# Two heads to a group of 32 rows in queries and keys, with the mask on the keys

## The diff under test

A group of 32 rows holds two heads of 16 in place of one head twice. Queries and keys are 256 columns each: heads 0 to 7 in the first 128, and heads 8 to 11, twice, in the second. For the scores of one head the keys' other 16 rows are zeroed by a mask. Keys in SBUF keep three groups of 128: the first two are the same 128 columns under two masks, written by one broadcast tensor_tensor, the third is written by a tensor_scalar under a mask that differs by half of the partitions. The heads' order changes, and the projection's rows are laid out to match. The weight tile shrinks from 1152 to 896 columns.

```diff
+QW = 2 * P
+HEAD = (0, 2, 4, 6, 1, 3, 5, 7, 8, 10, 9, 11)
-        AC = 2 * QC + D + D
+        AC = 2 * QW + D + D
-        q_sb = sb("q_sb", [P, 2, QC], F32)
+        q_sb = sb("q_sb", [P, 2, QW], F32)
...
-                    act_e.activation(q_sb[:, n % 2, :], bank[:, Q_BANK, 0:QC], ACT.Copy,
-                                     scale=low_heads[:, :]).then_inc(s_q, 1)
+                    act_e.activation(q_sb[:, n % 2, :], bank[:, Q_BANK, 0:QW], ACT.Copy,
+                                     scale=UN * SCORE).then_inc(s_q, 1)
...
+            dve.tensor_scalar(masks[:, 1:2], low_heads_i[:, :], UN / HD, None, ALU.mult).then_inc(s_dconst, 1)
+            dve.tensor_scalar(masks[:, 0:1], low_heads_i[:, :], -UN / HD, UN, ALU.mult, ALU.add).then_inc(s_dconst, 1)
...
-                    dve.tensor_scalar(k_sb[:, n % 2, :], bank[:, T_BANK, 0:QC], UN, None, ALU.mult).then_inc(s_k, 1)
+                    dve.tensor_tensor(k_sb[:, n % 2, 0:QW].rearrange("p (c k) -> p c k", c=2),
+                                      bank[:, T_BANK, 0:P].unsqueeze(1).broadcast_to([P, 2, P]),
+                                      masks[:, 0:2].unsqueeze(2).broadcast_to([P, 2, P]), ALU.mult).then_inc(s_k, 1)
+                    dve.tensor_scalar(k_sb[:, n % 2, QW:], bank[:, T_BANK, P:QW], masks[:, 2:3], None,
+                                      ALU.mult).then_inc(s_k, 1)
...
                     for c in range(CH):
                         cols = slice(c * P, (c + 1) * P)
+                        of = c // 2 * P
...
-                            ins = pe.matmul(bank[:, r, cols], q_sb[rows, n % 2, cols], k_sb[rows, n % 2, cols],
+                            ins = pe.matmul(bank[:, r, cols], q_sb[rows, n % 2, of:of + P], k_sb[rows, n % 2, cols],
...
             def heads_of(base_col, b, done):
-                for c in range(CH):
+                for c in range(2):
...
-                                            v_sb[:, n % 2, RG * c + r, :], probs_t[:, r, c, :],
+                                            v_sb[:, n % 2, HEAD[RG * c + r], :], probs_t[:, r, c, :],
```

More of the change, by code:

```diff
@@ L90, in build @@
         low_heads_i = sb("low_heads_i", [P, 1], I32)
-        low_heads = sb("low_heads", [P, 1], F32)
+        masks = sb("masks", [P, CH], F32)
         minus_half = sb("minus_half", [P, 3], F32)
@@ L485, in _ @@
             act_e.wait_ge(s_warm, 1)
-            act_e.wait_ge(s_dconst, 1)
             def piece_hi(n):
@@ L615, in _ @@
             dve.wait_ge(s_v, 1)
-            dve.tensor_scalar(low_heads[:, :], low_heads_i[:, :], UN * SCORE / HD, None, ALU.mult).then_inc(s_dconst, 1)
+            dve.tensor_scalar(masks[:, 1:2], low_heads_i[:, :], UN / HD, None, ALU.mult).then_inc(s_dconst, 1)
+            dve.tensor_scalar(masks[:, 0:1], low_heads_i[:, :], -UN / HD, UN, ALU.mult, ALU.add).then_inc(s_dconst, 1)
+            dve.wait_ge(s_dconst, 2)
+            for c in range(2):
+                rows = slice(c * (P // 2), (c + 1) * (P // 2))
+                dve.tensor_copy(masks[rows, 2:3], masks[rows, c:c + 1]).then_inc(s_dconst, 1)
+            dve.wait_ge(s_dconst, 4)
             dve.memset(mv[:, :, :, :].rearrange("p a m c -> p (a m c)"), 1.0).then_inc(s_zero, 1)
@@ L822, in body @@
                 if i == -2:
-                    split_lo(0, 2 * QC)
-                    split_mix(0, 2 * QC)
+                    split_lo(0, 2 * QW)
+                    split_mix(0, 2 * QW)
                 maxima(i + 1, 0)
@@ L828, in body @@
                 if i == -2:
-                    split_lo(2 * QC, AC)
-                    split_mix(2 * QC, AC)
+                    split_lo(2 * QW, AC)
+                    split_mix(2 * QW, AC)
                 if i in (-1, 0, 1):
@@ L1063, in scores @@
                     pe.wait_ge(s_q, n + 1)
-                    pe.wait_ge(s_k, n + 1)
+                    pe.wait_ge(s_k, 2 * (n + 1))
                     for r in range(RG):
@@ L1095, in embedded_t @@
                     if first:
-                        upto(pe, s_k, clip(n, NT))
+                        upto(pe, s_k, 2 * clip(n, NT))
                         upto(pe, s_Tlo, n)
@@ L1107, in attended_t @@
                     if first:
-                        upto(pe, s_k, clip(n + 3, NT))
+                        upto(pe, s_k, 2 * clip(n + 3, NT))
                         upto(pe, s_Tlo, n + 3)
@@ L1144, in keys_of @@
                         pe.wait_ge(s_wsplit, 2)
-                    heads_of(QC, T_BANK, s_K)
+                    heads_of(QW, T_BANK, s_K)
             def queries_of(n):
@@ L1170, in values_of @@
                     if within(m, NT):
-                        hi, lo, mix = parts(2 * QC, D)
+                        hi, lo, mix = parts(2 * QW, D)
                         ins = five(bank[:, V_BANK, 0:D],
@@ L1177, in values_of @@
                             pe.wait_ge(s_bias, 9)
-                        hi, lo, mix = parts(2 * QC + D, D)
+                        hi, lo, mix = parts(2 * QW + D, D)
                         to = bank[:, V_BANK, D:2 * D]
@@ L1318 @@
     w = a["L0_attn_w_qkv"].T
-    twice = [np.repeat(w[:, n * D:(n + 1) * D].reshape(D, HEADS, 1, HD), 2, axis=2).reshape(D, QC)
-             for n in range(2)]
-    laid["wqkvp"] = halves(np.concatenate(twice + [w[:, 2 * D:], a["L0_attn_w_proj"].T], axis=1))
+    twice = [np.concatenate([w[:, n * D:(n + 1) * D], w[:, n * D + P:(n + 1) * D]], axis=1) for n in range(2)]
+    proj = a["L0_attn_w_proj"].T.reshape(HEADS, HD, D)[list(HEAD)].reshape(D, D)
+    laid["wqkvp"] = halves(np.concatenate(twice + [w[:, 2 * D:], proj], axis=1))
     wr = np.concatenate([a["L0_ffn_Wsc"], a["L0_ffn_Wsu"]], axis=1)
```

## The program it belongs to

```python
h = layer_norm(word_emb[ids] + pos_emb + type_emb) * gamma + beta     # 16 sequences x 128 tokens x 192
qkv = einsum('bsd,ed->bse', norm(h), w_qkv).reshape(b, s, 3, 12, 16)   # 12 heads of 16
scores = einsum('bhqe,bhke->bhqk', q, k) * 16 ** -0.5
h = h + softmax(scores) @ v @ w_proj.T + b_proj
out = h + expert_mix(norm(h))     # 4 common experts, then 4 unique ones for the dropped tokens
```

## Baseline

| what | value |
| --- | --- |
| profiled execution's own time | 337.46 us |
| its span | 335.4 us |
| busy in the span: PE, DVE, ACT, POOL | 80%, 65%, 57%, 58% |
| scores (L1071) begin on the chain at | 63.57, 78.94, 94.31, 109.69, 117.22, 124.74, 132.27 us |
| DVE busy, 60 to 130 us, by slices of 10 us | 8.55, 8.38, 9.69, 8.69, 8.90, 9.17, 8.34 us |
| ACT busy in the same slices | 9.56, 8.49, 8.39, 9.56, 8.61, 8.58, 9.56 us |

### Its profile

One profiled execution on the slowest core, in us unless ns is written; L12 is line 12 of the kernel. 1 busy time (PEld: TensorE's weight loads), 2 busy tenths in 40 slices (PEclk: granted clock), 3 DMA queues, 4 the chain that ended last, 5 costly groups with the idle time before them and its releaser, 6 DMA issues.

```text
span 335.4 us, 9950 instructions
## 1 busy us (share of the span) xinstructions
PE 268.9 (80%) x3518; PEld 247.9 (74%) x3518; DVE 217.7 (65%) x633; ACT 191.1 (57%) x584; POOL 193.8 (58%) x208
## 2 busy tenths in 40 slices
PE   0066888999999999975118999988998999999950
PEld 0055677888888888754007999978997999999940
DVE  1657999898988977662755877796664444444310
ACT  1217887989898988960205444553774555455510
POOL 5788548677878545245025455574665666664350
PEclk9999999999999999996557999997999999999995
DMA  3761004422613031314603133335452224341000
GB/s 95 235 263 38 15 26 132 115 73 81 205 43 112 29 109 44 106 32 116 235 16 96 29 58 51 59 40 139 98 109 45 49 44 59 53 56 18 2 1 0
DMA packets 18432, 26.21 MB, mean 78 GB/s; under 512 B 6704, under 2 KB 14608, under 8 KB 18384
## 3 DMA queue, kind: packets, MB, share of 16 engines
q1 hardware_dynamic: 11088, 17.29, 16.3%
q0 software_dynamic: 7296, 8.28, 13.6%
HBM read 19.65 MB, written 7.01 MB: 79 GB/s over the span
## 4 chain that ended last, share of the span: by engine, by line
PE 55%; DVE 12%; POOL 10%; ACT 8%; issue 7%; DMA 4%; DVEq 0%; POOLq 0%; ACTq 0%
PE bank L1048 20%; PE bank L1287 19%; ACT probs L512 5%; POOL xn L383 3%; DMA h<-in_word,ids_sb 3%; PE bank L1071 3%; PE bank L1042 3%; PE bank L1089 3%; POOL rstd L375 2%; PE bank L1043 2%; DVE negmax L789 2%; POOL xn L392 2%; POOL h L358 2%; DVE t_lo L730 1%; DVE stage L927 1%
## 5 line engine op out<-in xcount | busy, mean ns | idle before, releaser
L461 POOL DMA_INDIRECT out<-y,idx_out x34 | 55.7, 1638 | 52.8 <-DVE y L1002 50.8
L1287 PE MATMUL bank<-e,stage 128*128 x408 | 74.5, 333 | 0.8 <-DVE yb L998 0.8
L599 ACT ACTIVATE stage<-bank,b_sb 128x128 f32<-128x128 f32 x204 | 57.1, 368 | 25.9 <-PE bank L1048 25.5
L1287 PEld LDWEIGHTS bank<-e,stage 128*128 128x128 f32 x408 | 66.3, 192 | 1.0 <-issue 1.0
L1048 PE MATMUL bank<-xg_hi,w 128*128 128x128 f16 x612 | 62.7, 223 | 0.0
L1048 PE MATMUL bank<-xg_lo,w 128*128 128x128 f16 x408 | 60.7, 223 | 0.0
L512 ACT ACTIVATE probs<-bank,negmax 128x128 f32<-128x128 f32 x192 | 53.7, 408 | 5.0 <-DVE negmax L789 4.9
L1048 PEld LDWEIGHTS bank<-xg_hi,w 128*128 128x128 f16 x612 | 53.3, 100 | 0.4
L449 POOL DMA_INDIRECT xg<-xrows,idx_in x34 | 35.9, 1056 | 26.5 <-DVE idx_in L940 16.5
L998 DVE TENSOR_TENSOR yb<-bank,b_sb 128x192 f32<-128x192 f32 x34 | 12.2, 358 | 54.1 <-PE bank L1287 49.4
L579 ACT ACTIVATE xg_hi<-bank 128x256 f16<-128x256 f32 x34 | 13.1, 384 | 56.8 <-PE bank L1043 56.8
(11 more groups left out here) (201 smaller groups left out, 654.4 us busy)
## 6 DMA issues: line engine op xcount, KB each, us to landing
w_f<-in_wexp SPq DMA_DIRECT2D x8, 768.0 KB, 4.5
e<-in_wexp SPq DMA_DIRECT2D x8, 576.0 KB, 4.5
out<-h SPq DMA_DIRECT2D x16, 96.0 KB, 1.7
xrows<-xn SPq DMA_DIRECT2D x16, 96.0 KB, 1.7
stage<-in_wqkvp SPq DMA_DIRECT2D x2, 576.0 KB, 4.2
b_sb<-in_b SPq DMA_DIRECT2D x1, 768.0 KB, 4.5
xg<-xrows,idx_in POOLq DMA_INDIRECT x34, 3.2
out<-y,idx_out POOLq DMA_INDIRECT x34, 3.6
```

The source lines that it names most:

```text
L461: pool.indirect_dma_start(out=out, out_offset=bass.IndirectOffsetOnAxis(ap=idx_out[:, o:o + 1], axis=0), in_=y[:, o % YB, :], in_offset=No ...
L599: ins = act_e.activation(act[:, par, f * P:(f + 1) * P], bank[:, 2 * par + half, (f % 3) * P:(f % 3 + 1) * P], ACT.Gelu, bias=b1_sb[:, ds( ...
L1287: ins = pe.matmul(to, act[:, 1 - par, c * P:(c + 1) * P], wide(e_2[:, ds(found[o], 1), c * D:(c + 1) * D]), start=(c == 0), stop=(c == FC ...
```

## Measured

The kernel needs nearly the same time, 0.48% less.

The kernel after took 336.17 us (median of 20 runs, 334.91 to 337.08), the kernel before 337.53 us (20 runs, 336.80 to 338.62): a ratio of 0.9952, 95% interval 0.9940 to 0.9963. It is faster by 1.4 us, 0.5%, where 3.3 us were forecast.

The account below looks back on a forecast made before the run. The attention loop's bound differs by stretch: rounds through GpSimd's second norm from 48 to 109 us, TensorE with keys and queries after. Gains 0.8 + 1.5 + 1.0 = 3.3 us, from 337.0 to 333.7 us, range 329.5 to 337.2.

Parts of the forecast that it names:

- The late steps: Attention loop from 109 us on: TensorE bounds; of 0.56 us removed matmuls, 0.35 to 0.4 counts per step, four steps, 1.5 us.
- The next limit: From 109 us on: ScalarE (exponentials, queries, turned copies) sets the step after a gain of 0.35 to 0.4 us.
- The paired steps: Attention loop, 48 to 109 us: keys and queries run beside two-step rounds, so eight steps gain perhaps 0.1 us each, 0.8.
- The first steps: Start of the attention loop: shorter queries copy, smaller weight load and splits gain together about 1 us.
- VectorE as the danger: Attention loop: VectorE 0.15 us later in each of 16 steps, 2.4 us lost, giving 339.4 us; slower given 0.09.
- the first two terms: Gains of 0.8 us from eight steps at 48 to 109 us and 1.5 us from four steps after 109 us.
- the third: Gain of 1.0 us in the loop's first steps, from the shorter queries copy and smaller weight load and splits.

## Looking back

### Why the forecast had the side right and more than twice the size

**The main cause.** The ten matmuls per step that the change removes were not what a step waited for. With eight of them removed from the kernel before and nothing else changed, the way from the second sequence's scores to the last one's took 107.40 us in place of 107.41, and TensorE's weight loads waited 7.4 us for the exponentials in place of 2.3 (60 to 138 us). The step is set by a loop: scores, first maximum on VectorE, twelve exponentials with one copy among them on ScalarE, the last turn (TensorE's transposing of the probabilities), values and projection, the next scores. In the late steps it takes 7.52 us. Right behind it stood a second loop in the kernel before, TensorE's work with keys and queries and the short wait for VectorE's low halves of the split operands ahead of the keys, at 7.38: with two of the twelve exponentials left out, the kernel before fell to 7.38 us a step and the changed kernel to 7.0 to 7.2. Neither VectorE's nor ScalarE's sum of work sets the step: the changed kernel gives VectorE more to do and gained more by the shorter exponentials, and its queries copy on ScalarE is 0.2 us shorter (666 to 468 ns) while the step moved by 0.01.

**The late steps: the step that failed.** The prediction said that from 109 us on the chain is on TensorE with keys and queries in it, and that 0.35 to 0.4 us of the 0.56 us of removed matmuls would count in each of four steps, until ScalarE sets the step: 1.5 us. Measured: 7.53 us a step before, 7.52 after. The next limit was named, but no row was given for where it stood; it stood 0.01 us below the step and not 0.35 to 0.4. The chain ran through TensorE because the profile books next to no idle time on it, but two limits lay 0.14 us apart, and the chain names one of them. A row of the chain before did show it: nine turns in 1.13 us where three take 0.33. The 0.14 us over is waiting for exponentials, and the work cut ahead of them came back as more of that wait. The Trainium skill (Perfetto Trace Analysis, opening note) calls matmul busy time a bad metric of closeness to the roofline, as matmuls are pipelined; this trace agrees, with TensorE busy 9.93 of 10 us from 120 to 130 us, where its cut work was worth nothing.

**The paired steps.** The prediction gave eight steps 0.1 us each, as keys and queries run beside a round of two steps that passes through GpSimd's norms. The round was read rightly, but it gained nothing: it grew from 15.37 to 15.49 us. The cause is VectorE's longer keys copy; in a run of the changed kernel with a single keys copy of the old length the round was 15.36 us again. VectorE's operations behind the keys come 0.11 to 0.13 us later against GpSimd, and GpSimd's two norms of a step then take 1.87 us in place of 1.76.

**The first steps.** The prediction gave them about 1 us for the shorter queries copy and the smaller weight load. At the fifth sequence the changed kernel was 1.49 us ahead. Of that, 0.50 is the smaller weight tile: with the tile padded back to 1152 columns the second sequence's scores came at 31.97 us, without padding at 31.47. That size is from one trace each; over all traces the first maxima start at 24.96 to 25.41 us with 896 columns and at 25.81 to 26.41 us with 1152. Another 0.39 came in the steps between 32 and 47 us; the shorter queries copy alone gave 0.23 there in the kernel before. With a single keys copy of the old length the changed kernel gained 0.60 in these steps, so VectorE's longer copy took 0.21 of it back. Another 0.42 came in a single step (7.06 us in place of 7.48) by luck of timing, told below. The other 0.18 of the start is accounted for by no run; two kernels with the same start, the kernel before and the one with the shorter queries copy alone, differed as much (32.15 and 32.32 us).

**VectorE as the danger.** The prediction named a slower way: VectorE 0.15 us later in every step, 339.4 us. The delay was real, 0.11 to 0.13 us a step, but it did not count in each step. Against the changed kernel with a single keys copy it cost 0.21 us from the second to the fourth scores, where the chain passes through the keys copy (0.33 us at 35.88 and at 43.70), and 0.45 us from the fifth to the last, 0.34 of it in the rounds through GpSimd. In the fifth step it gained 0.42, so that 0.24 us were lost from the second to the last scores, not 2.4.

**The sum.** To the last scores: 0.68 at the start, 0.39 to the fourth scores, 0.42 in the fifth, less 0.28 given back, is 1.21 us (139.56 to 138.35), close to the 1.36 us between the medians. The forecast was 0.8 + 1.5 + 1.0 = 3.3; the first two terms were -0.28 together, and the third 1.49. The estimated operation lengths were near, but for the short keys copy: queries 468 ns (forecast 500), keys 416 and 343 (420 and 280).

### What to carry to other kernels

Before work is cut from an engine that looks full, ask what the next loop would take without it: leave the work out of a copy of the kernel and see if the step moves; here that one run would have replaced the largest term of the sum. Look for waits inside rows that count as busy, such as nine equal operations that take longer than three times three; they show that a second limit stands right behind the first. If two limits are tied, both have to be shortened, and the change that was worth 0.53 us from the second to the last sequence's scores was worth 2.03 us once the exponentials were shorter.

### What the runs showed of the hardware

In these rows GpSimd's norm is held up by VectorE operations that read two tensors in SBUF, by whole operations. In the step that ends with the fifth sequence's scores the two norms took 2.54 us before and 1.78 us after, at the same sizes. GpSimd's timeline of the kernel before, then of the kernel after, and VectorE's of the same two:

```profile
51.91 2.54 POOL L383 TENSOR_SCALAR xn<-h,mv,rstd 128x192 f32<-128x192 f32 x2
```

```profile
50.84 1.78 POOL L385 TENSOR_SCALAR xn<-h,mv,rstd 128x192 f32<-128x192 f32 x2
```

```profile
52.87 0.43 DVE L714 SCALAR_TENSOR_TENSOR h<-h,mv,gamma_sb 128x192 f32<-128x192 f32 x1
53.22 0.95 DVE L690 SCALAR_TENSOR_TENSOR e_w<-w_f,masked 128x768 f16<-128x768 f32 x1
```

```profile
51.92 0.42 DVE L721 SCALAR_TENSOR_TENSOR h<-h,mv,gamma_sb 128x192 f32<-128x192 f32 x1
52.26 0.98 DVE L697 SCALAR_TENSOR_TENSOR e_w<-w_f,masked 128x768 f16<-128x768 f32 x1
```

After, the norms end at 52.62 us, 0.28 behind the end of the first VectorE operation (52.34) and in the middle of the long one; before, at 54.45 us, 0.28 behind the end of the long one (54.17). The first VectorE operation ended 1.39 us behind the norms' start before (53.30 less 51.91) and 1.50 after (52.34 less 50.84): 0.11 us decided on which side of a 0.95 us operation GpSimd came, and the step took 7.06 or 7.48 us by it; with the keys copy of the old length in the changed kernel the norms took 2.54 us and the step 7.48 again, and the norms ended at 52.94 us, 0.28 behind the end of the long operation (52.66). The Trainium skill (SBUF — State Buffer, Who interferes with whom) says that a VectorE instruction with two SBUF inputs contends with a GpSimd instruction that reads SBUF, and calls the shared port pair an exclusive lock; these rows agree, with 0.28 us from the one's end to the other's in each case.

TensorE's granted clock fell from full (2.4 GHz) to half (1.2) in the thin stretch behind the loop, at a different moment in each kernel. The windows of 2 us of the kernel before (from:to and length, busy us and count, granted clock, DMA share, GB/s), then of the kernel after:

```profile
150.00:152.00 2.00, 1.17 (x12) 1.00 0.38 114
152.00:154.00 2.00, 0.71 (x6) 0.84 0.20 57
```

```profile
148.00:150.00 2.00, 1.21 (x8) 0.99 0.15 48
150.00:152.00 2.00, 1.83 (x10) 0.50 0.23 66
```

In the kernel after, four matmuls of the last sequence's projection then took 0.64 us at 150.43 where the same four of the sequence before it had taken 0.33 at 147.57, at the full clock, and the lead over the kernel before, 1.2 us up to then, was 0.34 us when the first gather of the expert stage began (172.63 and 172.97 us). This belongs to the profiled execution of each kernel. The spans differ less than the medians (335.4 to 335.2, 337.53 to 336.17), which fits it. In the timed runs the mean granted clock varied as well, from 0.935 to 0.946 over the 20 runs of the kernel after. At 0.940 to 0.943, six of these have a median of 335.5 us, and eleven of the 45 runs of the kernel before that were taken beside the experiments have 337.3: at a like clock, though in different rounds, the two kernels lie about 1.8 us apart, where the medians of all runs lie 1.36 apart. What the clock adds to or takes from the change was not isolated.
